# A bidirectional state-space block with feed-forward: states as 128 channels by 4 states, softplus in one activation

### What does this kernel compute?

```python
u = silu(conv(x @ in_w.T) + conv_b)                # per direction, (L, 256)
dt, Bm, Cm = split(u @ xproj_w.T)                  # 8, 16 and 16 wide
delta = softplus(dt @ dt_w.T + dt_b)               # (L, 256)
A = -exp(Alog)                                     # (256, 16)
dA = exp(einsum('bld,dn->bldn', delta, A))
dBu = einsum('bld,bln,bld->bldn', delta, Bm, u)
h = dA[t] * h + dBu[t]                             # scan over t
y[t] = einsum('bdn,bn->bd', h, Cm[t]) + u[t] * Dp
out = (y * silu(z)) @ out_w.T                      # then norms, feed-forward, norms
```

### Which lines change?

A unit becomes 128 channels on the partitions by 4 states along the free axis (states r, r+4, r+8, r+12), with no states on the partitions. So delta is read where it lies, without copies; C goes to all 128 partitions, in one buffer for both sequences; delta*B*u takes 8 matmuls of 128 columns of weights instead of 32 of 32; the sum over the states uses the identity as weights, four matmuls a unit, unit by unit, into one accumulation a tile. Where one state's row begins, the decay is a zero that is set once, in place of a huge delta. Softplus is one activation, with its table loaded ahead. The order of the other steps stays. The diff, cut:

```diff
-NEAR = 2
+NPR = 8
...
+                 "dbu0 f1:xT dbu1 f0:dut1 f0:dt2 dbu2 f0:dt3 dbu3 f1:in0 f1:in1 dbu4 dbu5 sum0 sum1 sum2 sum3 f1:z1 f0:z3 "
+                 "f1:in2 f1:in3 f0:z2 f1:z0 dbu6 f0:dut2 f1:xd0 f1:xd1 dbu7 dbu8 f0:dut3 dbu9 f1:dt0 f1:dt1 f1:dt3 dbu10 "
+                 "dbu11 sum4 sum5 sum6 sum7 f1:dt2 dbu12 f1:bt0 dbu13 dbu14 dbu15 sum8 sum9 sum10 sum11 f1:dut0 f1:bt1 sum12 "
+                 "sum13 sum14 sum15 f1:dut1 dbu16 dbu17 b0:combine dbu18 dbu19 f1:dut2 dbu20 dbu21 dbu22 sum16 sum17 sum18 "
+                 "sum19 dbu23 dbu24 f1:dut3 dbu25 dbu26 f1:z2 dbu27 sum20 sum21 sum22 sum23 f1:z3 dbu28 dbu29 dbu30 sum24 "
+                 "sum25 sum26 sum27 b0:xT dbu31 b0:a3 b0:a1 b0:a2 b0:b0 dbu32 b0:b1 dbu33 b0:a0 b0:b3 b0:b2 dbu34 sum28 "
+                 "sum29 sum30 sum31 dbu35 dbu36 b1:combine b0:h1_1 b0:h1_3 dbu37 dbu38 sum32 sum33 sum34 sum35 dbu39 b0:h1_0 "
...
+                 "f0:silu_u2 tables_softplus f0:sp0 f0:sp1 tables_exp f0:xd1 f0:dut0 decay0 decay1 decay2 decay3 f1:xT "
+                 "f0:dut1 decay4 decay5 decay6 tables_softplus f0:sp2 f0:sp3 tables_silu f1:silu_u1 f0:silu_z2 f1:silu_u0 "
+                 "f1:silu_z1 f1:silu_z0 f0:silu_z3 f1:silu_u2 f0:dut2 f1:silu_u3 tables_exp decay7 decay8 f1:xd0 decay9 "
+                 "f1:xd1 decay10 f0:dut3 decay11 decay12 decay13 decay14 decay15 tables_softplus f1:sp0 f1:sp1 f1:sp2 f1:sp3 "
...
+    "sp": steps("c00 cl00 c01 cl01 affine ffn c10 cl10 c11 cl11 out0 out1 out2"),
...
-        REP = sb("delta_rep", [128, NREP, NR, L])
-        CR = sb("c_rep", [128, SEQS, 2, NK, L])
-        DA = sb("decays", [128, NDA, NK * L])
+        CR = sb("c_rep", [128, 2, NS, L])
+        DA = sb("decays", [128, NDA, NK * L + 1])
         DG = sb("b_on_diagonals", [128, 2, NG, NS // 2, GT])
         DUT = sb("du_t", [128, NQ, NG, 128])
-        PR = sb("prod", [128, 2, NR, NK, L])
-        AR = sb("a_rep", [128, 2 * DT * NR, NK])
+        PR = sb("prod", [128, NPR, NK, L])
+        AR, A_LOG = sb("a", [128, NQ, NR, NK]), sb("a_log", [128, NQ, NR, NK])
         HS = sb("state_between_stretches", [128, DT * NR, NK])
...
         def decays(u):
 
-            return DA[:, u % NDA, 0:NK * unit(u)[5]]
+            s, q, d, r, l, n = unit(u)
+            if l:
+                return DA[:, u % NDA, 0:NK * L].rearrange("p (k l) -> p k l", l=L)[:, :, 1:1 + n]
...
-            return part(PR[:, u // NR % 2, u % NR, :, :], unit(u)[5])
+            n = unit(u)[5]
+            return PR[:, u % NPR, :, :].rearrange("p k l -> p (k l)")[:, 0:NK * n].rearrange("p (k l) -> p k l", l=n)
...
-                for j in range(NJ):
-                    rows = c_dram[s, d].rearrange("(m j) l -> j m l", j=NJ)[j:j + 1]
-                    sp.dma_start(CR[DW * j:DW * (j + 1), s, d, :, :],
-                                 rows.to_broadcast([DW, NK, L])).then_inc(c_in[s][d], 16)
...
-            def rep_load(n):
-
-                s, q, _, _ = TILES[n]
-                group = [g for g in GROUPS[s] if q in g][0]
-                sp.wait_ge(delta_out[s][group[0]], 16)
-                if n >= NREP:
-
-                    sp.wait_ge(dA_ready, (n - NREP + 1) * NR)
-                for j in range(NJ):
-                    sp.dma_start(REP[DW * j:DW * (j + 1), n % NREP, :, :],
-                                 delta_dram[s, q].rearrange("(r p) l -> p r l", p=DW)) \
-                        .then_inc(rep_in[n % NREP], 16)
+                if s:
+
+                    last = NR * DT * (d + 1)
+                    sp.wait_ge(pool_prod_ready, products_before(last, True))
+                    if products_before(last, False):
+                        sp.wait_ge(prod_ready, products_before(last, False))
+                for r in range(NR):
+                    rows = c_dram[s, d].rearrange("(k r) l -> r k l", r=NR)[r:r + 1]
+                    sp.dma_start(CR[:, d, r:NS:NR, :], rows.to_broadcast([128, NK, L])).then_inc(c_in[s][d][r], 16)
...
+                s, n = int(step[1]), int(step[-1])
+                done(pool, "act", f"f{s}:sp{n}")
...
-                nc.gpsimd.tensor_tensor(state(u), state(u), CR[:, s, d, :, l:l + n], ALU.mult).then_inc(pool_prod_ready, 1)
+                nc.gpsimd.tensor_tensor(state(u), state(u), CR[:, d, r:NS:NR, l:l + n], ALU.mult).then_inc(pool_prod_ready, 1)
...
+            nc.gpsimd.memset(DA[:, :, ::L], 0.0).then_inc(edges_ok, 1)
...
-                elif kind == "relu":
+                elif kind == "sp":
                     made(f"{st}:dt{n}")
-                    if s:
-
-                        done(act, "dve", *(f"f{s - 1}:delta{g[0]}" for g in GROUPS[s - 1]))
-                    act_fn(RELU[:, n, :], psum(f"{st}:dt{n}"), ACT.Relu, bias=db[:, n:n + 1]).then_inc(sem_, 1)
-                elif kind == "abs":
-                    made(f"{st}:dt{n}")
-                    if s:
-                        done(act, "dve", *(f"f{s - 1}:delta{g[0]}" for g in GROUPS[s - 1]))
-                    act_fn(EX[:, n, :], psum(f"{st}:dt{n}"), ACT.Abs, bias=db[:, n:n + 1]).then_inc(sem_, 1)
-                elif kind == "exp":
-                    q = group(s, n)
-                    done(act, "act", *(f"{st}:abs{i}" for i in range(q.start, q.stop)))
-                    act_fn(EX[:, q, :], EX[:, q, :], ACT.Exp, scale=-1.0).then_inc(sem_, 1)
-                elif kind == "square":
-
-                    q = group(s, n)
-                    done(act, "act", f"{st}:exp{n}")
-                    act.wait_ge(const_ok, 4)
-                    act_fn(SER[:, q, :], EX[:, q, :], ACT.Square, scale=3.0 ** -0.5, bias=root[:, 0:1]).then_inc(sem_, 1)
+                    act_fn(DEL[:, s, n, :], psum(f"{st}:dt{n}"), ACT.Softplus, bias=db[:, n:n + 1]).then_inc(sem_, 1)
...
             def decay(u):
 
                 s, q, d, r, l, n = unit(u)
                 done(act, "dve", "a_neg")
-                rep_ready(act, u)
+                done(act, "act", f"f{s}:sp{q}")
+                act.wait_ge(edges_ok, 1)
+                act.wait_ge(zeros_ok, 1)
                 if u >= NDA:
                     act.wait_ge(scan_done, u - NDA + 1)
-                delta_ = psum("f0:rep_delta")[:, L * u:L * (u + 1)] if u < NEAR else REP[:, u // NR % NREP, r, l:l + n]
+                if n < L and not l and u < first_short + NDA:
+
+                    act_fn(DA[:, u % NDA, n:NK * n:L], zeros[:, 0:2], ACT.Copy)
+                lo, hi, pitch = l + (d == 0 and not l), l + n - d, L if l else n
                 for k in range(NK):
-                    i_ = act_fn(decays(u)[:, n * k:n * (k + 1)], delta_,
-                                ACT.Exp, scale=AR[:, NR * q + r, k:k + 1])
+                    i_ = act_fn(DA[:, u % NDA, pitch * k + 1:pitch * k + 1 + hi - lo], DEL[:, s, q, lo:hi],
+                                ACT.Exp, scale=AR[:, q, r, k:k + 1])
                 i_.then_inc(dA_ready, 1)
...
-            def soft(step):
-
-                st, name = step.split(":")
-                s, kind, n = int(st[1]), name[:-1], int(name[-1])
-                g = [g for g in GROUPS[s] if g[0] == n][0]
-                q = slice(g[0], g[-1] + 1)
-                sem_ = counts("dve", step)
-                if kind == "series":
-                    done(dve, "act", f"{st}:square{n}")
-                    nc.vector.scalar_tensor_tensor(SER[:, q, :], SER[:, q, :], 13.0 / 16, EX[:, q, :],
-                                                   ALU.add, ALU.mult).then_inc(sem_, 1)
-                elif kind == "large":
-                    done(dve, "act", f"{st}:exp{n}")
-                    nc.vector.tensor_scalar(big[:, q, :], EX[:, q, :], SMALL, None, ALU.is_ge).then_inc(sem_, 1)
-                elif kind == "select":
-                    on_act = f"{st}:large{n}" in ORDER["act"]
-                    done(dve, "act" if on_act else "dve", f"{st}:large{n}")
-                    done(dve, "dve", f"{st}:series{n}")
-                    done(dve, "act", f"{st}:ln{n}")
-                    mask = over[:, q, :].bitcast(mybir.dt.uint32) if on_act else big[:, q, :]
-                    nc.vector.copy_predicated(SER[:, q, :], mask, LN[:, q, :]).then_inc(sem_, 1)
-                elif kind == "delta":
-                    done(dve, "dve", f"{st}:select{n}")
-                    done(dve, "act", *(f"{st}:relu{i}" for i in range(q.start, q.stop)))
-                    nc.vector.tensor_tensor(DEL[:, s, q, :], RELU[:, q, :], SER[:, q, :], ALU.add).then_inc(sem_, 1)
-                elif kind == "du":
-                    done(dve, "dve", f"{st}:delta{n}")
-                    nc.vector.tensor_tensor(DU[:, q, :], DEL[:, s, q, :], U[:, s, q, :], ALU.mult).then_inc(sem_, 1)
-                elif kind == "mark":
-
-                    first = 0 if n < DT else L - 1
-                    done(dve, "dve", f"{st}:du{n}")
-                    nc.vector.memset(DEL[:, s, q, first:first + 1], FAR).then_inc(sem_, 1)
+            def du(step):
+
+                s, n = int(step[1]), int(step[-1])
```

(204 more changed lines are left out.)

45 lines of the change are left out of this document (6 added, 39 removed), and 69 rows, old and new, of the table ORDER.

### What did one profiled run look like?

One profiled execution on the slowest core, in us unless ns is written; L12 is line 12 of the kernel. 1 busy time (PEld: TensorE's weight loads), 2 busy tenths in 40 slices (PEclk: granted clock), 3 DMA queues, 4 the chain that ended last, 5 costly groups with the idle time before them and its releaser, 6 DMA issues.

```text
span 197.6 us, 7842 instructions; the slowest of 8 cores (192.7 to 197.6 us)
## 1 busy us (share of the span) xinstructions
PE 150.2 (76%) x3390; PEld 115.4 (58%) x3390; DVE 152.5 (77%) x245; ACT 121.4 (61%) x281; POOL 80.2 (41%) x75
## 2 busy tenths in 40 slices
PE   7766689578698642997415958672999999999991
PEld 7544466355474430676303836441767788899991
DVE  2799989999999999998406679999799794544005
ACT  2647598795998991029009776892999730493150
POOL 6000119325530898701039967328445913201002
PEclk9999789999999995599975795899699999999998
DMA  4833013302335000199983823003000000000000
GB/s 66 169 101 109 25 44 97 84 0 83 83 90 133 3 7 0 58 178 285 242 209 97 181 55 109 3 3 106 3 0 3 5 3 0 0 5 27 0 3 27
DMA packets 13091, 13.32 MB, mean 67 GB/s; under 512 B 2224, under 2 KB 12280, under 8 KB 12800
## 3 DMA queue, kind: packets, MB, share of 16 engines
q1 hardware_dynamic: 13056, 12.81, 26.4%
HBM read 11.29 MB, written 1.25 MB: 63 GB/s over the span
## 4 chain that ended last, share of the span: by engine, by line
PE 42%; DVE 29%; issue 17%; SPq 5%; ACT 3%; DMA 2%; POOL 1%; DVEq 0%; ACTq 0%; POOLq 0%
DVE prod L900 14%; PE bank L1097 11%; PE dbu L960 8%; DVE u L801 4%; PE bank L1090 4%; PE y L979 3%; PE dbu L1097 3%; PE bank L1111 3%; DVE normed L724 2%; SPq L405 2%; DVE prod L907 2%; PE bank L1057 2%; DVE delta L777 2%; DVE u L796 2%; SPq L367 1%
## 5 line engine op out<-in xcount | busy, mean ns | idle before, releaser
L528 POOL TENSOR_TENSOR prod<-prod,c_rep 128x1024 f32<-128x1024 f32 (+1 forms) x32 | 61.9, 1944 | 31.8 <-DVE prod L900 16.0
L900 DVE TENSOR_TENSOR_SCAN prod<-decays,dbu 128x1024 f32<-128x1024 f32 (+1 forms) x32 | 63.4, 2005 | 13.7 <-ACT decays L668 7.2
L668 ACT ACTIVATE decays<-delta_rep,a_rep 128x256 f32<-128x256 f32 (+1 forms) x152 | 56.7, 455 | 17.8 <-issue 12.3
L960 PE MATMUL dbu<-b_on_diagonals,du_t 64*32 64x128 f32 x2048 | 41.6, 288 | 24.3 <-issue 12.5
L960 PEld LDWEIGHTS dbu<-b_on_diagonals,du_t 64*32 64x32 f32 x2048 | 30.6, 111 | 36.3 <-issue 19.5
L464 POOL TENSOR_TENSOR rstd<-var_eps,minus_half 128x1 f32<-128x1 f32 (+1 forms) x14 | 8.6, 616 | 56.4 <-DVE var_eps L717 56.4
L979 PE MATMUL y<-prod,fold 128*32 128x256 f32 (+1 forms) x320 | 19.2, 392 | 4.5 <-DVE prod L907 4.4
L554 ACT ACT_TABLE_LOAD x17 | 21.8, 1283 | 1.0 <-PEq L1159 0.7
L979 PEld LDWEIGHTS y<-prod,fold 128*32 128x32 f32 x320 | 11.3, 128 | 11.3 <-DVE prod L907 6.3
L893 DVE TENSOR_TENSOR_SCAN prod<-decays,state_between_stretches,dbu 128x128 f32<-128x128 f32 x32 | 12.4, 457 | 2.6 <-PE dbu L960 2.6
L626 ACT ACTIVATE du_t<-bank 128x512 f32<-128x512 f32 x8 | 4.7, 583 | 13.7 <-PE bank L1057 13.7
(11 more groups left out here) (120 smaller groups left out, 222.0 us busy)
## 6 DMA issues: line engine op xcount, KB each, us to landing
delta_rep<-delta_rows SPq DMA_DIRECT2D x36, 128.0 KB, 3.1
c_rep<-c_rows SPq DMA_DIRECT2D x16, 128.0 KB, 3.5
h_t<-in_h_t_dram SPq DMA_DIRECT2D x2, 1024.0 KB, 10.8
w_t<-in_w_t_dram SPq DMA_DIRECT2D x3, 256.0 KB, 5.3
delta_rows<-delta SPq DMA_DIRECT2D x3, 256.0 KB, 2.6
x_tok<-in_x_dram SPq DMA_DIRECT2D x2, 128.0 KB, 3.5
in_t<-in_in_t_dram SPq DMA_DIRECT2D x2, 128.0 KB, 3.9
z_t<-in_in_t_dram SPq DMA_DIRECT2D x1, 256.0 KB, 4.6
```

What stands on the lines that cost most here:

```text
L528: nc.gpsimd.tensor_tensor(state(u), state(u), CR[:, s, d, :, l:l + n], ALU.mult).then_inc(pool_prod_ready, 1)
L668: i_ = act_fn(decays(u)[:, n * k:n * (k + 1)], delta_, ACT.Exp, scale=AR[:, NR * q + r, k:k + 1])
L900: nc.vector.tensor_tensor_scan(h_, a_, b_, 0.0, ALU.mult, ALU.add).then_inc(scan_done, 1)
L960: i_ = mm(o, DUT[rows, q, g, DW * r:DW * (r + 1)], DG[rows, d, g, j:NS // 2:NJ, :], start=True, stop=True)
```

### How long did it take before?

| | |
|---|---|
| time, median of 3 runs | 198.92 us (198.66 to 200.81) |
| profiled execution: span of the slowest core | 197.6 us (all cores 192.7 to 197.6) |
| busy, TensorE matmul / weight load | 150.2 us (76%) / 115.4 us (58%) |
| busy, VectorE / ScalarE / GpSimd | 152.5 us (77%) / 121.4 us (61%) / 80.2 us (41%) |
| matmuls of delta*B*u (L960) | 41.6 us busy, 24.3 us idle before them |
| matmuls of the sums over states (L979) | 19.2 us busy |
| scans of whole rows (L900), on VectorE | 63.4 us busy |
| products with C on GpSimd (L528) | 61.9 us busy |
| mean granted TensorE clock of this core | 0.911 |

### What did the forecast say?

TensorE and VectorE were taken to share the limit. From 199 us, 13 saved, then 4 (first sequence), 11 (second sequence's TensorE-bound part) and 3 (short stalls) added gave 204 us, 8 in 10 between 193 and 214.

### Did it help?

The kernel now needs 6.2% more time.

The changed kernel takes 211.56 us (median of 4 runs, 210.63 to 211.84), against 199.07 us before: a ratio of 1.062, 95% interval 1.056 to 1.068, so 6% slower. The kernel before ran again with the experiments, 198.16 us (median of 7 runs); their ratios are to that. In one of the three runs of the kernel before with wide sums (238.09 us) cores 4 to 7 show a granted clock of 0.82 to 0.88, against 0.96 to 0.97 on cores 0 to 3, and span 228.5 to 236.3 us against 214.7 to 216.9 us; its ratio leaves that run out.

A forecast was written before the change was run, and what follows sets the result against it.

The forecast's parts named there:

- A tile's sums grow by 5.2 us, from 1.93 to 7.1 us: Sums over states on TensorE: 16 full-width identity matmuls a full tile take 7.1 us, 5.2 us more; 41 us over the kernel.
- delta*B*u doesn't shrink with its instruction count: On TensorE, 32 overlapping matmuls take 1.12 us; 8 wider ones in two row halves should take 0.9 to 1.2 us.
- The waits of the second sequence for copies of delta vanish, some 9 us: Second sequence: two scans wait 3.03 and 6.42 us while delta's copies pass; removing the copies saves some 9 us.
- The TensorE-bound end loses 11 us, and 2 to 4 us of short stalls come on top: Second sequence's TensorE-bound part: wider sums add some 15 us, 4 hidden in waits; short stalls add 2 to 4 us.
- The start gains about 4 us: At the start, the matmul spreading delta goes, 2.01 us, and by estimate as much again of softplus steps.
- In the first sequence what softplus gave is spent on bursts of sums, and scan 16 comes about 4 us later: First sequence: a 7 us burst of sums holds up delta*B*u, spending softplus's gain; sums before scan 16 delay it about 4 us.

### Why the direction was right and the size too small

The main cause: the sum over states now fills the whole matmul array. Before, four fold matmuls, each 32 columns wide, ran side by side, and a full tile's 16 took 1.93 us; now each takes the array for itself, and the 16 take 7.07 us, 3.7 times as long. Over the kernel the sums grew from 19.2 to 57.6 us of TensorE. The kernel before with only its sums widened took 219.25 us, 10.3% more; the changed kernel with three of its four sum matmuls left out took 182.33 us, 8.1% less than before.

The prediction said slower, 204 us, 193 to 214; the kernel took 211.56 us, 12.5 us more than before where about 5 us had been forecast. Point by point, with the stages of core 4:

- *A tile's sums grow by 5.2 us, from 1.93 to 7.1 us.* Right: 7.07 us.
- *delta*B*u doesn't shrink with its instruction count.* Right: 1.12 us for a full unit before, 1.16 us after. Four full-width matmuls of 128 columns in the feed-forward took 0.89 us, 0.2225 us each. By an estimate at that price 32 narrow matmuls would take 7.1 us one after the other, so they ran many abreast; the 8 wide ones, in two row halves, would take 1.78 us.
- *The waits of the second sequence for copies of delta vanish, some 9 us.* The time is as forecast: scan 16 to scan 24 took 22.47 us before and 13.51 us after. The reason is right only in part. Without the copies and with three quarters of the sums left out, scan 16 came at 83.09 us and the stage took 12.68 us, so the copies were a cause of the waits. But with only the sums widened and the copies in place it took 13.74 us: scan 16 came at 107.70 us, later than scan 20 with its wait had come before (105.13 us). In the changed kernel the delay of the first sequence would have removed these waits in any case, so the saving and the delay are not two independent terms, and the match to 9 us is partly luck.
- *The TensorE-bound end loses 11 us, and 2 to 4 us of short stalls come on top.* Right in sum: of 13 to 15 us, 13.0 us were lost from scan 29 to the end, and TensorE has no gap there any more (43.73 of 43.73 us up to the last sums).
- *The start gains about 4 us.* Wrong: the first scan starts 0.2 us later, 0.1 us earlier on the median core. Softplus and the matmul that spread delta are gone, but on core 4 the first delta*B*u then waits 1.13 us for the B diagonals on VectorE, and takes 2.08 us itself, at a granted clock of 0.50. With softplus alone changed in the kernel before, the median core's start did gain 1.9 us.
- *In the first sequence what softplus gave is spent on bursts of sums, and scan 16 comes about 4 us later.* This is the step that failed most: from scan 0 to scan 16 the stage grew by 10.6 us. The sums were priced as a hold-up of a stage that VectorE limits. But four full tiles add 4 x 5.1 = 20 us, and TensorE was already busy for 47.15 of 63.54 us: 67 us don't fit into 63.5. The limit moved to TensorE (67.34 of 74.09 us). Of the 10.6 us, 7.3 us lie between scan 15 and scan 16, where TensorE is busy without a gap for 18.92 us and VectorE waits for the sums of two tiles. The other 3.2 us came earlier, with waits of VectorE such as 4.92 us for delta*B*u. Spreading the sums of the first three tiles between the other matmuls brought the stage only from 74.09 to 72.62 us, so the burst was not the main thing. What VectorE was spared (61.87 to 54.78 us) wasn't lost: with the sums widened and the old softplus and layout kept, the stage took 81.13 us.

The two large misses are 4 us at the start and 6.6 us in the first sequence; the table of stages adds up to 14.8 us for this core, 10 us more than the forecast's 5 us.

The gains of the change are real. With three quarters of the sums left out, TensorE's work on sums is about what it was (17.7 us busy against 19.2 us), and the kernel is 16 us faster than before. Beside wide sums the rest of the change, softplus included, is worth about 8 us (a ratio of 1.062 against 1.103 to the kernel before), nearly all of it in the first sequence (74.09 against 81.13 us). One softplus alone, in the kernel before, brought 1.8% (194.99 us). On the median core the start became 1.9 us shorter and the first sequence 3.2 us, while scan 16 to scan 24, with the copies still there, stayed at 23.0 us (22.2 us before).

### What carries over to other kernels?

When a change moves work from one engine to another, add the new work to the busy time of the engine that receives it, stage by stage, and compare that with the stage's length: 47 us and 20 us more in a stage of 63.5 us is a new limit. It is a floor: the stage came out at 74 us, and 72.6 us with the same work in another order. Here the 16 matmuls of a full tile's sums used a quarter of the array's columns each, ran four abreast and took 1.93 us; in the layout that makes each of them fill the array they took 7.07 us, 3.7 times as long, although the instruction count stayed the same. So compare how much of the array a layout's matmuls fill, and not only their number. A wait that a change removes may also vanish because an earlier stage became longer: count it as a gain only together with that stage.

### What did the runs show of the hardware?

The matmuls in the two row halves of the array overlapped, but not wholly: the 8 wide matmuls of a unit, which use 64 rows each, took 1.16 us (at 59.52 us, granted clock 1.00). By an estimate from 0.89 us for four full-height matmuls of 128 columns, also at a clock of 1.00, they would have taken 8 x 0.2225 = 1.78 us one after the other, and 0.89 us fully abreast.

At the start of the changed kernel the granted clock fell from 1.00 to 0.50, on all eight cores, between 21 and 26 us. On core 4 that is just as the first delta*B*u begins (25.59 us). The windows of core 4 (columns as above, the clock third from the end):

```profile
22.00:24.00 2.00, 1.74 (x44) 1.65 (x46) 1.30 (x4) 1.30 (x2) 0.80 (x1) 1.00 0.40 90
24.00:26.00 2.00, 0.87 (x14) 0.66 (x10) 2.00 (x4) 1.50 (x4) 0.00 (x0) 0.77 0.85 176
26.00:28.00 2.00, 2.00 (x18) 1.65 (x16) 0.51 (x2) 2.00 (x6) 0.00 (x0) 0.50 1.04 206
28.00:30.00 2.00, 2.00 (x18) 1.78 (x16) 2.00 (x1) 1.87 (x5) 0.00 (x0) 0.50 1.06 319
```

TensorE was busy for 0.87 of the 2 us before. That unit took 2.08 us instead of 1.16 us. In the kernel before with one softplus alone the clock stayed at 1.00 from 20 to 26 us on that core, and its first scan began at 24.59 us instead of 27.77 us. The clock explains only a part of this. In the changed kernel with three quarters of the sums left out, whose start is the same, that core's first unit also took 2.08 us, at a clock of 0.50, and yet its first scan began at 25.78 us. The 2 us between these two were lost before that unit: in the changed kernel this core's TensorE stood idle for 3.48 us until the weights of z had been loaded, its matmuls with them began at 12.46 us, against 10.39 us with three quarters of the sums left out, and its clock was at 0.50 from 12 to 18 us, against 1.00. What of the remaining 1.2 us is the clock's, and what the order of the small matmuls, was not tried.
